# Output projection of a cosine-reweighted linear attention: three products of split operands replaced by one plain f32 product

### What is the reference?

```python
xn = _layernorm(x)
q = relu(xn @ Wq.T + bq); k = relu(xn @ Wk.T + bk); v = xn @ Wv.T + bv
# per head: q_ = [q*sin, q*cos], k_ = [k*sin, k*cos]
kv = einsum('nld,nlm->ndm', k_, v)
z = 1.0 / maximum(einsum('nld,nd->nl', q_, k_.sum(axis=1)), 1e-4)
att = einsum('nld,ndm->nlm', q_, kv) * z[:, :, None]
o = einsum('ble,fe->blf', att, Wo) + bo          # the product that is changed
x = x + _layernorm(o)
h = concatenate([_layernorm(x), -_layernorm(x)], -1)
h = relu(s0 * h @ W0) * 2; h = relu(s1 * h @ W1) * 2; h = s2 * h @ W2
out = x + _layernorm(h)
```

### Which lines change?

`att` and the output weight stay plain f32. The weight is loaded straight into its own tile `wo`; the tiles `wo_hi`, `wo_lo`, `att_hi`, `att_lo` and their copies and subtractions are gone from ScalarE and VectorE, at the start and in each chunk. `project_o` waits for `att` itself and has one f32 product for each of two slices of the contraction where it had three.

```diff
-        wo_hi = sb("wo_hi", [P, KE, E], F32R)
-        wo_lo = sb("wo_lo", [P, KE, E], F32R)
+        wo = sb("wo", [P, KE, E])
...
-        att_hi = sb("att_hi", [P, KE, CH], F32R)
-        att_lo = sb("att_lo", [P, KE, CH], F32R)
...
-            sp.dma_start(wo_f, wo_t.rearrange("(k p) f -> p k f", p=P)).then_inc(s_first, 16)
+            sp.dma_start(wo[:], wo_t.rearrange("(k p) f -> p k f", p=P)).then_inc(s_first, 16)
...
             def project_o(c):
-                pe.wait_ge(s_atl, c * KE + KE)
+                pe.wait_ge(s_att, c * G + G)
                 for t in range(T):
                     m = slice(t * P, (t + 1) * P)
-                    last = passes(wp[t // 2][:, (t % 2) * E:(t % 2 + 1) * E],
-                                  [((att_hi[:, k, m], att_lo[:, k, m]), (wo_hi[:, k, :], wo_lo[:, k, :]))
-                                   for k in range(KE)])
+                    for k in range(KE):
+                        last = mm(wp[t // 2][:, (t % 2) * E:(t % 2 + 1) * E], att[:, k, m], wo[:, k, :],
+                                  k == 0, k == KE - 1)
                     if t % 2:
                         last.then_inc(s_op, 1)
...
-            def split_att(c, k):
-                act.wait_ge(s_att, c * G + 2 * k + 2)
-                after(act, s_op, c * 2)
-                nc.scalar.activation(att_hi[:, k, :], att[:, k, :], ACT.Copy).then_inc(s_ath, 1)
...
-            nc.scalar.activation(wo_hi[:], wo_f, ACT.Copy).then_inc(s_whi, 1)
...
-            def split_att(c, k):
-                dve.wait_ge(s_ath, c * KE + k + 1)
-                nc.vector.tensor_tensor(att_lo[:, k, :], att[:, k, :], att_hi[:, k, :].bitcast(F32),
-                                        ALU.subtract).then_inc(s_atl, 1)
...
-            split_w(2)
...
-            pool.wait_ge(s_wlo, 3)
+            pool.wait_ge(s_wlo, 2)
```

More of the change, by code:

```diff
@@ L140, in build @@
         wq_f = qsc[0][:, 0, :].rearrange("p (k e) -> p k e", k=KE)
-        wo_f = qsc[0][:, 1, :].rearrange("p (k e) -> p k e", k=KE)
         wkv_f = qsc[0][:, 2:4, :]
@@ L221, in build @@
         s_att = sem("att_ready")
-        s_ath = sem("att_hi_ready")
-        s_atl = sem("att_lo_ready")
         s_op = sem("o_in_psum")
@@ L765, in _ @@
             scale_v(NB, 1, 0)
-            split_att(0, 0)
             keep_q(NB, 0)
-            split_att(0, 1)
             split_x(NB + 1, yp)
@@ L780, in _ @@
             scale_v(NB, 3, 0)
-            split_att(1, 0)
             hidden(0, 7)
@@ L785, in _ @@
             hidden(0, 9)
-            split_att(1, 1)
             scale_v(NB + 1, 1, 1)
@@ L798, in _ @@
             hidden(0, 13)
-            split_att(2, 0)
             std(ln_2, 1)
@@ L809, in _ @@
             scale_v(NB + 2, 3, 2)
-            split_att(2, 1)
             keep_q(NB + 2, 2)
@@ L829, in both @@
                 hidden(f, 10)
-                split_att(c + 1, 0)
                 hidden(f, 11)
@@ L834, in both @@
                 scale_v(a, 2, pos)
-                split_att(c + 1, 1)
                 hidden(f, 12)
@@ L856, in ff_at @@
                 hidden(f, 10)
-                if attention:
-                    split_att(c + 1, 0)
                 std(ln_2, c)
@@ L1086, in split_w @@
             def split_w(n):
-                lo, full, hi = ((wkv_lo, wkv_f, wkv_hi), (wq_lo, wq_f, wq_hi), (wo_lo, wo_f, wo_hi))[n]
+                lo, full, hi = ((wkv_lo, wkv_f, wkv_hi), (wq_lo, wq_f, wq_hi))[n]
                 dve.wait_ge(s_whi, n + 1)
```

### What does the profiler show before the change?

How to read it: one execution, slowest core, us unless ns; L and a number is a source line. 1 busy time by engine, 2 the same in 40 slices (tenths; PEclk the granted TensorE clock), 3 DMA queues, 4 the chain that set the end, 5 groups by cost and what they waited for, 6 DMA issues and landing times.

```text
span 1025.1 us, 16886 instructions
## 1 busy us (share of the span) xinstructions
PE 981.4 (96%) x6001; PEld 583.6 (57%) x6001; DVE 721.8 (70%) x1498; ACT 424.5 (41%) x837; POOL 145.7 (14%) x157
## 2 busy tenths in 40 slices
PE   9898659999999999999999999999999999999995
PEld 8677345565565655656565555555646464655543
DVE  5878888877858586685957776868595959575331
ACT  5666434344534444444424343343333333334231
POOL 1201030201103011110302130303030303001000
PEclk9999879999999999999999999999999999999998
DMA  6211102021030211102011111111203031111011
GB/s 207 71 41 62 61 1 82 1 83 21 3 102 0 82 20 61 41 0 73 11 62 21 62 20 61 20 61 20 68 13 82 0 82 41 20 41 21 21 21 21
DMA packets 16432, 45.77 MB, mean 45 GB/s; under 512 B 3472, under 2 KB 5776, under 8 KB 16400
## 3 DMA queue, kind: packets, MB, share of 16 engines
q1 hardware_dynamic: 14096, 36.97, 10.6%
q0 software_dynamic: 2304, 8.39, 5.0%
HBM read 28.58 MB, written 16.78 MB: 44 GB/s over the span
## 4 chain that ended last, share of the span: by engine, by line
PE 70%; DVE 18%; issue 7%; ACT 4%; DVEq 0%; DMA 0%; ACTq 0%; POOLq 0%
PE ffp L341 36%; PE wp L341 16%; PE yp L341 15%; DVE att L1022 3%; DVE att L1017 2%; DVE h_lo L890 2%; DVE att L1029 2%; DVE qsc L1008 2%; PE acc L380 1%; DVE ln_stats L895 1%; ACT xn L675 1%; PE wp L421 1%; DVE x_lo L1065 1%; ACT v_f L699 1%; ACT h_hi L715 1%
## 5 line engine op out<-in xcount | busy, mean ns | idle before, releaser
L341 PE MATMUL ffp<-h_hi,w 128*128 128x512 f16 x1024 | 388.5, 379 | 0.0
L341 PE MATMUL ffp<-h_lo,w 128*128 128x512 f16 x1024 | 388.1, 379 | 0.0
L890 DVE SCALAR_TENSOR_TENSOR h_lo<-ffp,h_hi 128x512 f16<-128x512 f32 x192 | 131.3, 687 | 190.3 <-ACT h_hi L715 188.7
L715 ACT ACTIVATE h_hi<-ffp 128x512 f16<-128x512 f32 x192 | 113.9, 593 | 275.0 <-PE ffp L341 275.0
L341 PEld LDWEIGHTS ffp<-h_hi,w 128*128 128x128 f16 x1024 | 100.1, 98 | 123.5 <-issue 10.3
L341 PEld LDWEIGHTS ffp<-h_lo,w 128*128 128x128 f16 x1024 | 100.3, 98 | 118.2 <-issue 5.6
L341 PE MATMUL yp<-w,h_hi 128*128 128x256 f16 x512 | 113.7, 273 | 1.3 <-DVE att L1029 0.4
L341 PE MATMUL yp<-w,h_lo 128*128 128x256 f16 x512 | 113.5, 273 | 0.0
L1316 POOL TENSOR_TENSOR qsc<-q_all,pos_rows 64x512 f32<-64x512 f32 x64 | 83.8, 1309 | 203.8 <-PE yp L341 117.2
L1022 DVE RECIPROCAL att<-att 128x512 f32<-128x512 f32 x32 | 107.3, 3352 | 1.0
L1330 POOL DMA_DIRECT2D out<-fo x16 | 14.2, 889 | 498.5 <-ACT fo L721 498.5
(11 more groups left out here) (136 smaller groups left out, 1457.4 us busy)
## 6 DMA issues: line engine op xcount, KB each, us to landing
xa<-x SPq DMA_DIRECT2D x16, 512.0 KB, 3.2
pos_rows<-pos_rows_in SPq DMA_DIRECT2D x16, 512.0 KB, 4.4
x1n<-x SPq DMA_DIRECT2D x16, 512.0 KB, 3.2
out<-x1n SPq DMA_DIRECT2D x16, 512.0 KB, 4.9
out<-fo POOLq DMA_DIRECT2D x16, 512.0 KB, 5.3
h_hi<-k SPq DMA_DIRECT2D x2, 512.0 KB, 6.5
qsc<-wkv_t SPq DMA_DIRECT2D x1, 512.0 KB, 5.6
h_lo<-k SPq DMA_DIRECT2D x1, 512.0 KB, 4.9
```

What stands on the lines that cost most here:

```text
L341: return nc.tensor.matmul(dst, lhs, rhs, start=start, stop=stop)
L715: nc.scalar.activation(dst, hidden_bank(n)[:], ACT.Relu).then_inc(s_hh, 1)
L890: return nc.vector.scalar_tensor_tensor(out=dst, in0=src, scalar=scalar, in1=hi, op0=sign_op, op1=ALU.subtract)
```

### How fast was the old version?

| | value |
|---|---|
| median of 3 runs | 1025.43 us |
| profiled execution, own time | 1026.82 us |
| profiled execution, span | 1025.1 us |
| mean granted TensorE clock | 0.985 |
| TensorE busy | 981.4 us (96%) |
| VectorE busy | 721.8 us (70%) |
| ScalarE busy | 424.5 us (41%) |
| GpSimd busy | 145.7 us (14%) |

### What was expected?

TensorE was taken to bound the kernel, through its time for project_o. Sum: 1025.4 + 9.1 (longer product) - 0.3 (shorter waits) = 1034.2 us, range 1031.5 to 1036.0; chance of slower 0.90.

### What happened to the run time?

New time over old: 1.0128, so slower.

| | before | after |
|---|---|---|
| median | 1025.38 us (4 runs, 1025.04 to 1025.49) | 1038.78 us (4 runs, 1036.40 to 1039.76) |
| span of the profiled execution | 1025.1 us | 1037.6 us |
| ratio | | 1.0128, 95% interval 1.011 to 1.0145 |
| TensorE busy | 981.4 us | 990.6 us |
| VectorE busy | 721.8 us | 711.5 us |

The kernel became 13.4 us slower by the medians and 12.5 us by the two profiled spans. The 0.9 us between them lies inside the spread of the four runs of the kernel after. The forecast of 1034.2 us had the direction right and about two thirds of the size.

What follows compares the result with a forecast made beforehand.

Steps and rivals of the forecast that it cites:

- TensorE sets the pace, and only its own time for `project_o` counts: From 220 to 340 us TensorE is busy 119.98 of 120.00 us, so other engines' work in a chunk doesn't matter.
- Price of the product: In each chunk's project_o, eight f32 matmuls of 256 columns take 3.44 us against 2.87 us for 24 f32r ones.
- 9.1 us was the term: TensorE's added time for project_o: about 0.57 us a chunk, 9.1 us over 16 chunks.
- What is taken off VectorE and ScalarE buys about 0.3 us and costs nothing: Removing 21.9 us of VectorE and 20.1 us of ScalarE beside a full TensorE saves only about 0.3 us of short waits.
- The stall of 11.4 us ahead of the first transposition of x1: TensorE's one long stall, behind project_o(0), bias_o, norms and residual: lengthened some 0.4 us by the product, already in the sum.
- The strongest way to the other side: In project_o, f32 records 0.12 us apart: 1.9 us instead of 2.87, kernel near 1010 us; chance of faster 0.06.

### Why was the prediction right about the product and wrong about the time?

The kernel went from 1025.38 to 1038.78 us; 1034.2 us was forecast, in a range up to 1036.0. **Two causes: the plain f32 product is 0.58 us longer than the three f32r products in each of 16 chunks (about 9 us), and the removal of the splits let GpSimd hold up a small VectorE instruction on the critical chain in seven of the 16 chunks (about 3.5 us net of what the removal saves).** The first was forecast, the second wasn't.

- **TensorE sets the pace, and only its own time for `project_o` counts.** Right for the first half: from 220 to 340 us TensorE is busy 119.98 of 120 us before and after, and 0.58 us more for a projection came out as 0.58 us more per chunk. Wrong for the second half, for which no row was read. There, in the kernel before, the chain of waits already ran along VectorE: `h_lo`, two divisions and the norms in between, up to `layer2`. It had no slack: TensorE's last layer (`layer2`) started 7.19 us after the start of the layer block `layer1(f, 6)`, against 6.91 us in the two kernels in which the splits were gone and nothing collided. So 1.05 us more on that chain held TensorE up by 0.75 us per chunk, already ahead of `layer1(f, 6)`. The smaller wait ahead of `layer2` went with it, which leaves 0.53 us net.
- **Price of the product.** Right. Eight f32 matmuls of 256 columns were priced from the 512-column ones of the attention at 3.44 us; they took 3.45 us against 2.87 us. With the product alone changed the kernel took 1035.0 us beside 1024.91 us, and its span from the first projection on grew by 9.0 us; 9.1 us was the term.
- **What is taken off VectorE and ScalarE buys about 0.3 us and costs nothing.** This step failed. With the splits alone gone (three products of rounded operands, the low halves left out) and the product as short as before, the kernel took 1028.45 us beside 1024.91 us, slower by 0.36%. Two opposite effects are in it. Freeing VectorE does pay 0.23 us per chunk in seven chunks, 1.6 us in all (49.52 us from one projection to the next without the collision, 49.75 us with the product alone changed). The collision takes 50.27 - 49.52 = 0.75 us per chunk, 5.3 us in all. Net it is some 3.7 us the wrong way, where 0.3 us the right way was forecast; with the 9.0 us of the product that makes 12.7 us, and the spans of the kernels before and after differ by 12.5 us.
- **The collision, by instruction.** `ln_nmr`, a VectorE instruction of 4 elements a partition with both inputs in SBUF, took 1.21 us instead of 0.16 us in each of seven chunks. It started 0.07 us behind a GpSimd product of 64x512 and ended 0.02 us behind that product's end. Before, the subtraction `att_lo` had stretched GpSimd's previous product from 1.26 to 1.59 us, and `ln_nmr` fell, to within 0.06 us, into the gap of 0.19 us between two products. The kernel before already had six VectorE instructions of 4 elements that took 1.05 to 1.18 us beside such products, so the size of the effect could have been read before the change. Holding GpSimd back until `ln_nmr` was written gave 0.16 us again and 1031.3 us; so did a useless subtraction where `att_lo` had been, with 1032.38 us.
- This is what the Trainium skill states on the page "SBUF — State Buffer", section "Who interferes with whom": a DVE (VectorE) instruction with two SBUF inputs contends with a GpSimd instruction that reads SBUF, the port pair they share is an exclusive lock, and the order of issue decides who blocks. The trace agrees in both directions: `ln_nmr` took 1.05 us more and ended with the GpSimd product that it had started behind, and the GpSimd product that started 0.21 us behind `att_lo` took 0.33 us more, of the 0.47 us in which the two overlapped.
- **The stall of 11.4 us ahead of the first transposition of x1.** Right: it stayed 11.4 us, and the start of the transposition moved by the longer product alone, from 153.06 to 153.57 us.
- **The strongest way to the other side**, f32 records 0.12 us apart, did not happen: 3.45 us / 16 is 0.216 us a record.

What stays open: the four runs of the changed kernel spread over 3.4 us where those of before spread over 0.45 us, and the first projection starts between 134.3 and 137.0 us in the profiled executions of the six kernels. In two of them the code up to there is the same (136.8 and 134.3 us), so it is a difference between executions. Part of it shows in the first 25 us: in the changed kernel TensorE's matmuls of 512 columns take 0.63 us until 17.9 us and 0.39 to 0.40 us from 18.3 us on; with GpSimd held back the shorter time begins at 15.3 us, and the transposition that follows starts at 23.58 and 22.29 us. The mean granted clock of the four runs of the changed kernel points the same way: 0.989 in the run of 1036.40 us, 0.982 to 0.984 in the others. What sets that moment, and where the rest of the 2.5 us comes from, stays open.

### What carries over to other kernels?

Price a change of operand type on TensorE from the spacing of matmuls in the chain of waits: a plain f32 matmul of 256 columns took two records of 0.216 us and an f32r one 0.12 us, so one f32 product loses to three f32r ones by 20%. Before writing off the work taken from a partly idle engine as free, read one round of every stage and see which chain ends last there, then ask what the removed instruction had been holding back: here a subtraction of 0.68 us had kept GpSimd 0.33 us late and so out of the way of a critical 0.16 us instruction. The tell-tale in a trace is a tiny VectorE instruction whose time varies, here 0.16 us in most rounds and over 1 us in a few. A cure is to order the two engines outright (one wait on GpSimd's side was worth 5.6 us of span from the first projection on) and not to leave it to the phase in which they happen to meet.

### What did the runs show of the hardware that was not expected?

- A VectorE instruction of 0.16 us can last 1.21 us when it starts 0.07 us behind a GpSimd product of 64x512 f32, in all of seven rounds alike. `h_lo`, whose one input lies in PSUM and the other in SBUF, kept its 0.69 us while GpSimd's products ran (716.68 us in the kernel after).
- GpSimd leaves 0.17 to 0.19 us between its products, and a short VectorE instruction that falls in there, or starts 0.06 us ahead of the recorded end of a product, pays nothing (0.16 us at 709.93 us in the kernel before).
- Adding 0.68 us of useless VectorE work to each of eight chunks made the changed kernel faster, 1032.38 against 1038.78 us, on another occasion but with the distance between projections down from 50.27 to 49.52 us.
